# A mixture-of-experts layer on one core: in a routed tile, early weight casts ahead of the hidden rows' copies, the next tile's rows ahead of the late weight chunks

## The chip, the cores and the metric

The kernel runs on one core of a Trainium2 chip, as one program. The metric is the device time of one execution in microseconds. Engines are named as in the profile: PE is TensorE (PEld its weight loads), DVE is VectorE, ACT is ScalarE, POOL is GpSimd, and SP is SyncE, which here only starts transfers.

## The reference

The input is 625 rows of 768 floats. Two graph attention layers (GATv2, 20000 edges) come first and are added to the input; the change leaves them alone. What follows, cut to its core, is a mixture of 16 experts, of which expert 0 is applied to every row and three others are chosen for each row:

```python
x = x + gnn(layernorm(x))
xf = layernorm(x)                                   # 625 x 768
probs = softmax(xf @ gate_w + gate_b)               # expert 0 masked out
topv, topi = top_k(probs, 3)
combine[t, topi] += topv;  combine[:, 0] += 1.0
h = gelu(xf @ fc1_w[e] + fc1_b[e])                  # 768 -> 1536, each expert e
h = (h - mean(h)) * rsqrt(var(h) + 1e-5) * ln_w[e] + ln_b[e]
y = h @ fc2_w[e] + fc2_b[e]                         # 1536 -> 768
x = x + sum over e of combine[t, e] * y
```

## The kernel before

The function `mixture` runs tiles of 128 rows. Tiles 0 to 4 hold all rows for expert 0 (the shared tiles, `SHARED` is 5). The tiles from 5 on are routed: each holds rows of one expert, gathered from DRAM by a list of slots that the kernel itself made. In this execution 23 routed tiles follow, 5 to 27, in 15 groups, one group for each expert that has rows. A group has one to four tiles, and its weights are loaded once. Shared tiles are unrolled in Python (`j` is an int there); routed ones run in a loop `Fori(SHARED, end + 1)` on each engine, so that one body serves every routed tile, with conditional blocks (`If(g_next - g == 1)`) for what is done only when the next tile belongs to the next expert.

For a tile j the work is:

- POOL gathers the rows into `xg` (L1367 to L1375): first a DMA of the slot list `slot_idx` (L1371), then the indirect DMA from `token_rows` (L1374).
- PE turns the rows (`turn_tokens`, L1464) into banks 5 and 6. ACT copies them rounded to `xgT_hi` (`copy_tokens`, L1583 and L1584), and DVE subtracts to get the rest, `xgT_lo` (`token_parts`, L1688). A product of full precision is made of three with such halves.
- PE multiplies with w1 (`first_product`, L1479): 6 chunks of 128 rows of w1, 9 matmuls for each chunk.
- DVE adds the bias, ACT applies gelu, DVE normalises (`hidden` on both engines, L1596, L1699 to L1719).
- PE turns the hidden rows (`turn_hidden`, L1490) into banks 5 to 7, and ACT copies them to `hT` (`copy_hidden`, L1606).
- PE multiplies with w2 (`second_product`, L1503), 12 slices of 2 matmuls.
- DVE adds the bias and weighs the rows (`output`, L1728 and L1732), and POOL adds them to the result in DRAM (`add_rows`, L1381).

PE's order in step j is: first product of tile j with chunks 0 to 3, turn of tile j-1's hidden rows, first product with chunks 4 and 5, second product of tile j-1 with slices 0 to 7, turn of tile j+1's gathered rows, second product with slices 8 to 11. Then step j+1 begins.

The weights of w1 for the next expert arrive as raw chunks in three buffers, `w1_in_rows` (`RAW` is 3). ACT casts a chunk to `w1_hi` (`first_part`, L1178, called from `first_parts`), and DVE subtracts it from the raw chunk to get `w1_lo` (`second_part`, L1181, from `second_parts`). Chunks 0 to 2 are `EARLY`, chunks 3 to 5 are `LATE`. A cast waits for the chunk's DMA (`w1_in`) and until PE has used the old chunk (`w1_used`). SP may load a late chunk only when DVE has finished the early chunk in the same buffer (`load_w1`, L1270 to L1275, which waits on `w1_ok`), and an early chunk of the expert after that only when the late one is finished. w2 has no raw buffer; SP loads each of its six pieces once PE has used it (`load_w2`, L1277 to L1282). SP's loads stand in one order: where a group has one tile, the next expert's w1 comes ahead of this group's w2, else behind it.

POOL's order in step j (`tile`, L1395) is also fixed, and each entry waits for its own conditions: spread a bias row over the partitions, add_rows of tile j-2 (which waits for its y, made at the end of the step before), load the ln_b row, spread ln_w, load the fc2_b row, spread ln_b (waits for that row's DMA), load the next tile's first row, the slot list and the gather of tile j+1, spread fc2_b, load the next ln_w row.

Each engine runs its instructions in order, so an instruction that waits holds up those behind it. Semaphores carry the waits between engines. Before the first product, PE waits for `xgT_ok`, `xgT_lo_ok` and `biased`; before `second_product` it waits for `hT_ok`; before `turn_tokens`, for the gather (`xg_in`) and for all three copies of the hidden rows.

Of the kernel before, what the change touches and what calls it, by code (L numbers as in the profile page):

```python
# [52 lines left out]
SHARED = (N + S - 1) // S  # L53
# [1083 lines left out]
def mixture(nc, a, out, moe, sb, dram, bank, x_space, x_rows, ident, eps, before, ones, total_rows):  # L1137
# [47 lines left out]
    with stage(nc) as (ff, sem):  # L1185
# [73 lines left out]
        with nc.Block() as block:  # L1259
# [312 lines left out]
            def _(act):  # L1572
# [46 lines left out]
                        first_part(c).then_inc(w1_hi_ok, 1)  # L1619

                def step(j, again):
                    copy_hidden(j - 1, again)
                    if not isinstance(j, int):
                        g, g_next = group_of(act, j), group_of(act, j + 1)
                        with act.If(g_next - g == 1):
                            first_parts(g_next, EARLY, j + 1)
                        hidden(j)
                        with act.If(g_next - g == 1):
                            first_parts(g_next, LATE, j + 1)
                    elif j + 1 == SHARED:  # L1630
                        first_parts(1, EARLY, j + 1)
                        hidden(j)
                        first_parts(1, LATE, j + 1)
                    else:
                        hidden(j)
                    copy_tokens(j + 1)
                    load_out_slots(j - 1, again)

                act.wait_ge(x_var, 1)
# [17 lines left out]
                for j in range(1, SHARED):  # L1657
                    step(j, j > 1)
# [10 lines left out]
            def _(dve):  # L1669
# [192 lines left out]
                def step(j, again):  # L1862
                    if not isinstance(j, int):
                        g, g_next = group_of(dve, j), group_of(dve, j + 1)
                        with dve.If(g_next - g == 1):
                            second_parts(g_next, EARLY, j + 1)
                        hidden(j, True)
                        with dve.If(g_next - g == 1):
                            second_parts(g_next, LATE, j + 1)
                    elif j + 1 == SHARED:  # L1870
                        second_parts(1, EARLY, j + 1)
                        hidden(j, True)
                        second_parts(1, LATE, j + 1)
                    else:
                        hidden(j, True)
                    if isinstance(j, int) and j + 2 == SHARED:
                        merge()
                    token_parts(j + 1, True)
                    output(j - 1, again)

                def shared_parts(slices):
# [54 lines left out]
```

## Time and profile before

| | |
|---|---|
| time, median of three runs | 2219.34 us (2213.25 to 2223.84) |
| profiled execution | 2216.53 us, span of the core 2214.9 us |
| PE busy | 1819.6 us, 82% of the span |
| DVE busy | 1345.2 us, 61% |
| POOL busy | 875.1 us, 40% |
| ACT busy | 833.4 us, 38% |
| moved by DMA | 253.13 MB, mean 114 GB/s |
| mixture's steps with a routed tile or its preparation | 1389 to 2175 us |

All times in the trace are counted from the start of the span. A busy share is a mean over stages with different limits, and PE's does not tell how well it is used, as a matmul's end is modelled. In the waits, an engine is named with what released it last; a wait in which nothing is late on the profile is put down to "issue". "L1479" is line 1479 of the kernel before.

### The profile page before, as it was taken

Reading aid. Unit: us, or ns where it says so; the run is one execution under the profiler, and the core shown is the slowest. Engines: PE = TensorE matmul, PEld = TensorE weight load, DVE = VectorE, ACT = ScalarE, POOL = GpSimd, SP = SyncE. Lnnn points to the kernel's source line nnn. Section 1 sums busy time; section 2 is a strip of 40 time slices with the busy share of each in tenths; the row PEclk is TensorE's granted clock in tenths of the full one; section 3 lists DMA queues with packets and bytes.
Section 4 is the critical chain, followed back from the end, with each engine's and each line's share of the span. In section 5 each row is a group of like instructions: output and inputs, shape, how many; then the busy total and the mean of one; then the engine's idle time right before and its main releaser. Section 6 shows DMA issues by size and latency. Waiting matters only on the chain. (4 is left out here: it accounts for less than half of the span.)

```text
span 2214.9 us, 35616 instructions
## 1 busy us (share of the span) xinstructions
PE 1819.6 (82%) x8050; PEld 1316.7 (59%) x8051; DVE 1345.2 (61%) x1791; ACT 833.4 (38%) x1837; POOL 875.1 (40%) x887
## 2 busy tenths in 40 slices
PE   0468979999657598999966399999999999998995
PEld 0335557777557456777743267666676665675663
DVE  7986768888779334555533783547334656447542
ACT  0551047777555213333312222425222534324331
POOL 3790026666501103655641245333343333434431
PEclk9999989999877799999987689999999999999998
DMA  9400032111071302211202521576615688646644
GB/s 299 114 0 4 1 79 47 40 40 45 27 181 46 122 0 49 39 38 43 38 19 63 176 84 18 160 262 205 194 31 177 202 289 303 216 153 236 230 159 141
DMA packets 101911, 253.13 MB, mean 114 GB/s; under 512 B 33203, under 2 KB 33961, under 8 KB 101076
## 3 DMA queue, kind: packets, MB, share of 16 engines
q1 hardware_dynamic: 60994, 202.40, 27.3%
q0 software_dynamic: 22144, 21.97, 5.2%
q10 hardware_dynamic: 18720, 28.09, 4.9%
q8 instruction: 30, 0.49, 0.1%
q14 instruction: 23, 0.19, 0.0%
HBM read 221.55 MB, written 32.75 MB: 115 GB/s over the span
## 5 line engine op out<-in xcount | busy, mean ns | idle before, releaser
L1503 PE MATMUL psum<-w,work 128*128 128x384 f32 x1344 | 453.4, 495 | 0.0
L771 POOL DMA_INDIRECT logit_tab<-logit,idx x352 | 339.3, 964 | 247.3 <-issue 115.8
L1503 PEld LDWEIGHTS psum<-w,work 128*128 128x128 f32 x1344 | 258.8, 194 | 173.0 <-issue 10.9
L806 PE MATMUL psum<-fs_hi,pick 125*128 x704 | 250.3, 355 | 56.8 <-ACT pick L852 28.5
L1181 DVE TENSOR_TENSOR w_lo<-w_in_rows,w_hi 128x1536 fp32r<-128x1536 f32 x96 | 175.5, 1880 | 177.5 <-ACT w_hi L1178 167.5
L806 PE MATMUL psum<-fd_hi,pick 125*128 x704 | 255.9, 363 | 0.0
L904 DVE SCALAR_TENSOR_TENSOR relu<-psum,attn_s 128x768 f32<-128x768 f32 x176 | 161.7, 955 | 139.5 <-PE psum L806 131.2
L1365 POOL PARTITION_BROADCAST all_rows<-row x112 | 201.6, 1800 | 113.2 <-DMA row<-in_L_ffn_ln_b 64.0
L806 PE MATMUL psum<-fd_lo,pick 125*128 x704 | 239.8, 341 | 0.0
L806 PE MATMUL psum<-fs_lo,pick 125*128 x704 | 239.5, 340 | 0.0
L806 PEld LDWEIGHTS psum<-fs_hi,pick 125*128 125x128 f32 x704 | 133.6, 190 | 111.6 <-issue 93.6
L1606 ACT COPY work<-psum 128x512 f32<-128x512 f32 x84 | 43.8, 595 | 392.4 <-PE psum L1490 392.4
L852 ACT ACTIVATE pick<-away 125x512 fp32r<-125x512 f32 x176 | 111.3, 632 | 204.4 <-PE psum L806 173.0
L880 DVE SCALAR_TENSOR_TENSOR relu<-psum,attn_s 128x1536 f32<-128x1536 f32 x88 | 154.4, 1755 | 43.6 <-ACT relu L840 24.5
L656 PE MATMUL psum<-weights,xT 128*125 128x384 f32 x480 | 165.6, 503 | 10.9 <-DMA weights<-in_L_gnn_Wos 6.9
L1479 PE MATMUL psum<-w_hi,xgT_hi 128*128 128x512 f32 x504 | 157.3, 421 | 20.7 <-DVE xgT_lo L1688 14.9
L1381 POOL DMA_INDIRECT total_rows<-y,out_idx x28 | 46.7, 1667 | 321.2 <-DVE y L1732 308.9
L806 PEld LDWEIGHTS psum<-fd_hi,pick 125*128 125x128 f32 x704 | 133.4, 189 | 44.9 <-issue 4.1
L1479 PE MATMUL psum<-w_lo,xgT_hi 128*128 128x512 f32 x504 | 149.3, 405 | 0.0
L1479 PE MATMUL psum<-w_hi,xgT_lo 128*128 128x512 f32 x504 | 148.8, 404 | 0.0
L1178 ACT CAST w_hi<-w_in_rows 128x1536 fp32r<-128x1536 f32 x96 | 137.0, 1472 | 29.0 <-DMA w_in_rows<-in_L_ffn_fc_w 17.9
L1699 DVE TENSOR_TENSOR work<-psum,all_rows 128x512 f32<-128x512 f32 x84 | 52.6, 681 | 143.3 <-PE psum L1479 143.3
(318 smaller groups left out, 3016.5 us busy)
## 6 DMA issues: line engine op xcount, KB each, us to landing
w_in_rows<-in_L_ffn_fc_w SPq DMA_DIRECT2D x96, 768.0 KB, 6.5
w<-in_L_ffn_fc_w SPq DMA_DIRECT2D x96, 768.0 KB, 6.1
rows<-row_tab ACTq DMA_DIRECT2D x92, 256.0 KB
logit_tab<-absent SPq DMA_DIRECT2D x5, 2187.5 KB
pair<-logit_tab SPq DMA_DIRECT2D x5, 2187.5 KB
logit_tab<-logit,idx POOLq DMA_INDIRECT x352
weights<-in_L_gnn_W1s SPq DMA_DIRECT2D x1, 2304.0 KB
weights<-in_L_gnn_W1d SPq DMA_DIRECT2D x1, 2304.0 KB
```

The costliest lines, as they stand in the source:

```text
L656: last = nc.tensor.matmul(half_bank(m)[0:P, 0:HALF], xT[:, kk, t * P:(t + 1) * P], weights[:, c, kk, h * HALF:(h + 1) * HALF], start=(kk = ...
L771: nc.gpsimd.indirect_dma_start(logit_tab[k], bass.IndirectOffsetOnAxis(ap=idx[:, u:u + 1], axis=0), logit[:, u, :], None).then_inc(scatter ...
L806: last = nc.tensor.matmul(psum[0:EB, to + lo:to + hi], pick[:, i, v, side * EB:(side + 1) * EB], parts[side][half][:, bass.ds(tiles[2 * (i ...
L852: nc.scalar.activation(pick[:, i].rearrange("p v e -> p (v e)"), away[:, i % 2, :], ACT.Relu, scale=-1.0, bias=1.0).then_inc(pick_ok, 1)
L880: nc.vector.scalar_tensor_tensor(out=relu[:, i, :].rearrange("p (v d) -> p v d", v=2), in0=psum[0:EB, 3 * (i % 2) * 512:3 * (i % 2) * 512 ...
L904: last = nc.vector.scalar_tensor_tensor(out=relu[:, i, v * D:(v + 1) * D], in0=psum[0:EB, at:at + D], scalar=0.0, in1=attn_s[:, 1, :], op0 ...
L1178: return nc.scalar.copy(w1_hi[:, c, :], w1_in_rows[:, c % RAW, :])
L1181: return nc.vector.tensor_tensor(w1_lo[:, c, :], w1_in_rows[:, c % RAW, :], w1_hi[:, c, :].bitcast(F32), ALU.subtract)
L1365: nc.gpsimd.partition_broadcast(all_rows[:, n * FF:n * FF + width], row[:, n % 2, 0:width]).then_inc(spread, 1)
L1479: last = nc.tensor.matmul(bank[b][:], part_x[:, c, :], part_w[:, c, b * 512:(b + 1) * 512], start=(c == 0 and n == 0), stop=(c == KD - 1 a ...
L1503: last = nc.tensor.matmul(bank[3 + b][:, 0:HALF], hT[:, c, :], w2[:, c, b * HALF:(b + 1) * HALF], start=(c == 0), stop=(c == KF - 1))
L1699: nc.vector.tensor_tensor(h[:, b * 512:(b + 1) * 512], bank[b][:], all_rows[:, b * 512:(b + 1) * 512], ALU.add).then_inc(biased, 1)
```

## The change

In ACT's `step`, the casts of the next expert's early chunks move ahead of `copy_hidden(j - 1)`, in routed tiles and in the last shared one. `copy_tokens(j + 1)` moves ahead of the casts of the late chunks. In DVE's `step`, `token_parts(j + 1)` moves ahead of the subtractions of the late chunks. In the other shared tiles the order stays as it was (`merge` belongs to tile 3 alone). No instruction, wait or buffer is added or removed.

```diff
@@ -1619,21 +1619,25 @@
                         first_part(c).then_inc(w1_hi_ok, 1)
 
                 def step(j, again):
-                    copy_hidden(j - 1, again)
                     if not isinstance(j, int):
                         g, g_next = group_of(act, j), group_of(act, j + 1)
                         with act.If(g_next - g == 1):
                             first_parts(g_next, EARLY, j + 1)
+                        copy_hidden(j - 1, again)
                         hidden(j)
+                        copy_tokens(j + 1)
                         with act.If(g_next - g == 1):
                             first_parts(g_next, LATE, j + 1)
                     elif j + 1 == SHARED:
                         first_parts(1, EARLY, j + 1)
+                        copy_hidden(j - 1, again)
                         hidden(j)
+                        copy_tokens(j + 1)
                         first_parts(1, LATE, j + 1)
                     else:
+                        copy_hidden(j - 1, again)
                         hidden(j)
-                    copy_tokens(j + 1)
+                        copy_tokens(j + 1)
                     load_out_slots(j - 1, again)
 
                 act.wait_ge(x_var, 1)
@@ -1865,17 +1869,19 @@
                         with dve.If(g_next - g == 1):
                             second_parts(g_next, EARLY, j + 1)
                         hidden(j, True)
+                        token_parts(j + 1, True)
                         with dve.If(g_next - g == 1):
                             second_parts(g_next, LATE, j + 1)
                     elif j + 1 == SHARED:
                         second_parts(1, EARLY, j + 1)
                         hidden(j, True)
+                        token_parts(j + 1, True)
                         second_parts(1, LATE, j + 1)
                     else:
                         hidden(j, True)
-                    if isinstance(j, int) and j + 2 == SHARED:
-                        merge()
-                    token_parts(j + 1, True)
+                        if j + 2 == SHARED:
+                            merge()
+                        token_parts(j + 1, True)
                     output(j - 1, again)
 
                 def shared_parts(slices):
```

## Rows read from the trace of the kernel before

**Rows 1.** The page's chain that ended last: shares by engine
```profile
PE 23%; DMA 6%; issue 4%; DVE 4%; ACT 1%; POOL 1%; ACTq 0%; POOLq 0%; DVEq 0%; SPq 0%
```

**Rows 2.** Busy time by stretch: span, engines' busy (instructions), clock, DMA, GB/s; all, undisturbed
```profile
1389.32:2174.97 785.65, 746.85 (x2883) 517.60 (x2882) 417.20 (x450) 296.74 (x354) 297.24 (x263) 0.97 0.62 203
...
1614.37:1644.41 30.04, 30.04 (x122) 21.11 (x121) 11.39 (x15) 7.11 (x11) 13.04 (x11) 1.00 0.14 27
```

**Rows 3.** The same, sum of six steps with an expert change, turn in time
```profile
sum 195.21, PE 182.43 PEld 126.31 DVE 123.80 ACT 92.96 POOL 76.86; mean PE 30.40 PEld 21.05 DVE 20.63 ACT 15.49 POOL 12.81
```

**Rows 4.** The same, sum of five last tiles of experts with several tiles
```profile
sum 175.98, PE 160.95 PEld 109.36 DVE 114.51 ACT 77.54 POOL 63.94; mean PE 32.19 PEld 21.87 DVE 22.90 ACT 15.51 POOL 12.79
```

**Rows 5.** The same, one of the four consecutive single-tile steps, and their sum
```profile
1847.08:1881.26 34.18, 31.95 (x122) 21.77 (x121) 20.91 (x21) 15.57 (x17) 12.78 (x11) 0.95 0.86 300
...
sum 140.03, PE 129.05 PEld 88.59 DVE 84.37 ACT 62.24 POOL 48.71; mean PE 32.26 PEld 22.15 DVE 21.09 ACT 15.56 POOL 12.18
```

**Rows 6.** The same, sum of the nine steps without an expert change
```profile
sum 274.43, PE 274.42 PEld 193.34 DVE 94.52 ACT 64.00 POOL 107.72; mean PE 30.49 PEld 21.48 DVE 10.50 ACT 7.11 POOL 11.97
```

**Rows 7.** Waits from 1389 to 2175 us: us in total, times, longest
```profile
PE psum L1464 <- DMA work<-token_rows,slot_idx: 23.9, 9, 3.1
...
PE psum L1479 <- DVE xgT_lo L1688: 14.9, 10, 2.8
```

**Rows 8.** Chain of waits in an undisturbed step: start, us, what
```profile
1614.83 8.39 PE psum L1479 x36
...
1628.73 10.32 PE psum L1503 x32
...
1639.05 0.66 PE psum L1464 x6
```

**Rows 9.** Timeline around a first product that waited: start, us, operation
```profile
1670.71 5.09 DVE L1181 TENSOR_TENSOR w_lo<-w_in_rows,w_hi 128x1536 fp32r<-128x1536 f32 x3
...
1672.00 0.58 ACT L1583 CAST xgT_hi<-psum 128x512 fp32r<-128x512 f32 x1
...
1675.72 1.02 DVE L1688 TENSOR_TENSOR xgT_lo<-psum,xgT_hi 128x512 fp32r<-128x512 f32 x2
...
1676.97 1.45 PE L1479 MATMUL psum<-w_hi,xgT_hi 128*128 128x512 f32 x3 [2.06 <-DVE xgT_lo L1688]
```

**Rows 10.** Chain of waits, the first product behind that wait
```profile
1676.97 10.21 PE psum L1479 x36
```

**Rows 11.** Groups from 1389 to 2175 us, the cast of w1
```profile
L1178 ACT CAST w_hi<-w_in_rows 128x1536 fp32r<-128x1536 f32 x90 | 128.2, 1472 | 17.4 <-issue 10.9 <-DMA w_in_rows<-in_L_ffn_fc_w 6.3
```

**Rows 12.** Timeline of a multi-tile expert's last step, starting at 1708.38 us
```profile
1717.78 1.56 ACT L1606 COPY work<-psum 128x512 f32<-128x512 f32 x3 [13.13 <-PE psum L1490]
...
1720.12 4.22 ACT L1178 CAST w_hi<-w_in_rows 128x1536 fp32r<-128x1536 f32 x3 [0.78 <-issue]
...
1721.73 6.55 DVE L1181 TENSOR_TENSOR w_lo<-w_in_rows,w_hi 128x1536 fp32r<-128x1536 f32 x3 [10.98 <-ACT w_hi L1178]
...
1730.34 1.03 POOL L1374 DMA_INDIRECT work<-token_rows,slot_idx  x1 [4.76 <-DMA slot_idx<-slot_token]
```

**Rows 13.** DMAs issued at 1711.0, 1712.8 and 1730.3 us: KB, us to landing
```profile
w_in_rows<-in_L_ffn_fc_w SPq DMA_DIRECT2D x1, 768.0 KB, 10.1
...
row<-in_L_ffn_ln_b POOLq DMA_DIRECT2D x1, 6.0 KB, 8.7
...
work<-token_rows,slot_idx POOLq DMA_INDIRECT x1, 5.6
```

**Rows 14.** DMA issued at 1629.7 us, in the undisturbed step
```profile
work<-token_rows,slot_idx POOLq DMA_INDIRECT x1, 4.0
```

**Rows 15.** DMAs issued at 1853.3 and 1864.1 us, single-tile step from 1847.08
```profile
w_in_rows<-in_L_ffn_fc_w SPq DMA_DIRECT2D x1, 768.0 KB, 8.2
...
work<-token_rows,slot_idx POOLq DMA_INDIRECT x1, 9.8
```

## The prediction

> **What bounds the kernel now.** I call the stretch from one tile's first product to the next one's a step, and give times inside a step from its start. First the chain of work that ended last: the largest part by engine is TensorE, and DMA is next [rows 1]. The mixture's 24 steps from the last shared tile on take 785.65 us, and TensorE is busy for 746.85 of them [rows 2]. A step with no expert change costs 30.04 us and has no gap [rows 2]. So 24 such steps would take 720.96, and 64.7 us of this stretch is excess; that is all that a reordering here can win. The step boundaries are where the 54 matmuls of L1479 start. The sums by kind of step show where the excess lies:
> - six steps with an expert change in which the turned rows are ready in time: 195.21 - 6 x 30.04 = 15.0 us [rows 3];
> - five last tiles of experts with several tiles: 175.98 - 150.20 = 25.8 us [rows 4];
> - four experts with one tile that follow on another expert with one tile: 140.03 - 120.16 = 19.9 us [rows 5];
> - the nine plain steps: 274.43 - 270.36 = 4.1 us [rows 6].
>
> Then the waits of TensorE in this stretch: two kinds, the xgT_lo wait ahead of the first product (14.9 us) and the gathered rows' wait ahead of the turn (23.9 us) [rows 7]. That is 38.8 of 64.7 us; the rest is TensorE at a lower clock behind such a wait. After the wait of 2.06 us the first 36 matmuls take 10.21 us [rows 10], against 8.39 undisturbed [rows 8]; with the slower first instructions of the undisturbed case counted, the step costs 31.4 against 30.04, or 1.36 us more. In such a step the granted clock is 0.95 over the whole, as in the line of [rows 5]: for some 3 us it is 1.2 instead of 2.4 GHz. Five steps show this slow start: the three in [rows 6]'s sum that take 31.4, and two in [rows 5]'s.
>
> **Part 1: DVE and ACT take the next rows ahead of the late chunks.** Before, DVE does three subtractions of late chunks (5.09 us) and only then the two of xgT_lo (1.02 us), and TensorE starts the next first product right behind these, 2.06 us late [rows 9]. The turn is done at 25.3 us in a step (1639.05 + 0.66 - 1614.4) [rows 8]. In the new order ACT copies then (0.58 us [rows 9] and a shorter one, 1.0 in all) until 26.4, and DVE is through with xgT_lo at 27.3. TensorE needs it at 30.0. So the wait goes whole, with 2.7 us to spare, and so does the low clock behind it: 15.0 + 5 x 1.36 = 21.8 us.
> What is late next are the late chunks. ACT had cast them while it waited for the turn; now it waits first, then casts 3 x 1.472 us and DVE subtracts 3 x 1.7 us ([rows 11] for the cast, 5.09 for three of [rows 9] for the subtraction). They end at 26.4 + 1.5 + 5.1 = 33.0, 3 us into the next step, where the third late chunk is wanted 12 us later: covered. If that cover were gone, each us would cost one. Behind them on DVE is output(j-1), which moves from about 31 to 33: y comes 2 us later against TensorE than undisturbed. Who waits is POOL: add_rows, then the row loads, slot_idx and the gather, in this order. In a step with free DMA the gather takes 4.0 us [rows 14] and there is room for those 2 us; in a loaded one POOL's chain waits for a row that lands at 12.9 us anyway (below), so it is not lengthened. I take zero; the bound is 2 us in each of nine steps. SP's loads of the expert after next wait for the late subtractions too, 1.6 us later than before; behind a single-tile expert they queue behind the last w2 chunk anyway.
>
> **Part 2: early chunks ahead of the copies of the turned hidden rows.** Now ACT copies at 1717.78 and casts from 1720.12 on, 11.7 us into the step that starts at 1708.38, while DVE stands idle for 10.98 us for these casts [rows 12]. New, a cast starts as its chunk lands and has been used. The first early chunk lands near 7 us in, so the first subtraction ends at 10 instead of 15 us, and SP issues the late chunks' loads some 5 us earlier, as it waits for nothing else. Three early subtractions end at about 16 instead of 20 us; gelu and normalisation follow earlier, off TensorE's path.
> The price: the copies wait for the third early chunk. In a multi-tile expert's last step it is issued at about 1711.0 and lands 10.1 us later [rows 13], at 12.7 us in; cast until 14.2, first copy until 14.8. The second product is due at 14.4 (1628.73 - 1614.4 [rows 8]). So it waits 0.4; the other four such steps have their third chunk up to 1.2 us later, and I take 0.9. In the consecutive single-tile steps SP issues the third chunk 6.2 us in (1853.3 - 1847.1) and it lands 8.2 us later [rows 15], at 14.3; copy at 16.4; TensorE waits 2.0 us. In the six steps of [rows 3] SP issues the third early chunk behind the last late subtraction of the step before, which in the new order ends 3 us in; even at the 8.2 us of [rows 15] it lands at 11.2, and the room is 14.4 - 1.5 - 0.6 = 12.3 us. Nothing is added.
> The gain: the gather. Today it starts 22 us in, under the late chunks' loads, and takes 5.6 us where free DMA takes 4.0 [rows 13, 14]; in the single-tile step it takes 9.8 us [rows 15]. Its slot list waited for 4.76 us [rows 12]. Chunks at one per about 2.5 us (the third early chunk at 12.7) bring the late ones down at about 15, 18 and 20.5 us. The slot list, issued at 16.5, lands by 20.5, the gather by 21.4 + 4.0 = 25.4, and the turn, wanted at 24.6 plus the 0.9 just lost, waits hardly at all. It waited 2.9 us with the low clock after it. So the five multi-tile steps keep 0.9 + 0.4 us each, 6.5 of 25.8. In the four single-tile ones w2's loads run beside the gather (I take 5.5 us, by the 5.6 of [rows 13]): slot list issued 17.3, landed 21, gather landed 27.3, wanted at 24.6 + 2.0. Each keeps 2.0 + 0.7, and I add 1.2 for a clock that falls in most of them: 3.9, or 15.6 in all, of 19.9 - 2.7 = 17.2.
>
> The Trainium skill ("DMA: Bandwidth & Descriptors", section on queues, rings and completion order) has two rules here that pull apart. One is that a DMA engine takes turns between queues by packet. By it a 6 KB row would not wait for whole chunks of another queue, moving the chunks would free little, and the second rival below would be the outcome. The other is that a semaphore's increment lands only behind every earlier write of its engine, across queues. The trace has the ln_b row landing 8.7 us after issue, at 1721.5, beside the third chunk at 1721.1 [rows 13]: that fits the second rule, which is the one that the gain here agrees with.
>
> **The sum.** Excess today 64.7; new 0 (six steps and their successors) + 6.5 + 15.6 = 22.1; gain 42.6 us. The profiled execution was 2216.5 us (span 2214.9), 2.8 under the median of 2219.3. So 2219.3 - 42.6 = 2177 us.
>
> **The rivals.**
> 1. All of the excess goes: the gather lands in time everywhere and the waits ahead of the second product stay near zero. 2219.3 - 64.7 = 2155. Against it: the third chunk's landing at 12.7 and 14.3 us is not moved by the change. Chance 0.10.
> 2. The gather stays as late as now, since its 16 engines are only busy at another time and w2's loads follow at once. Then part 1 alone pays, 21.8 us. The new waits ahead of the second product either hide in the turn's wait (2197.5) or add to it, 5 x 0.9 + 4 x 2.0 = 12.5 (2210). For it: the DMA share of 0.86 in a single-tile step [rows 5]. Chance 0.17.
> 3. Slower: ACT stands at an early cast while finished turned rows wait behind it, in the nine steps of [rows 4, 5], and the wait is long enough to drop the clock. Price: if the third chunk lands 1.5 us later than now, (0.9 + 1.5 + 1.36) x 5 + (2.0 + 1.5 + 1.36) x 4 = 38 us, with the gather no better, less 21.8: +16, or 2236. It decides from a mean new wait (clock included) of 21.8 / 9 = 2.4 us a step. Against it: what is issued ahead of the third chunk does not change. Chance 0.08.
> 4. The change does not bite: ACT's conditional block costs as much at its new place, or the late order only swaps which engine is awaited. Within 5 us of 2219. The xgT_lo wait behind 5.09 us of subtractions speaks against it. Chance 0.05.
>
> **How the numbers follow.** The forecast has 0.60, with its own bounds 2165 (rival waits at their least) to 2197 (2 us more in each of nine steps). The range 2160 to 2209 leaves out most of rival 1, rival 3 and rival 4, and an edge of rival 2: about 0.2. Runs of this kernel differ by up to 0.5% (11 us), which is about what a measurement can tell. Faster by more: 0.60 + 0.10 + nearly all of rival 2 = 0.84; within: rival 4 and an edge of rival 2, with some of the forecast's tail, 0.09; slower 0.07.
>
> **What would show it.** In the profile after, the wait of L1479 on xgT_lo is gone, and the start at 10.21 us with it. DVE's idle time ahead of the early subtractions falls, and SP's issues of late chunks come 5 us earlier in a step. ACT's casts wait on w_in_rows' DMA, and TensorE gets a new wait of L1503 on ACT's copies, 0.5 to 2.5 us in nine steps. The wait of L1464 falls from 23.9 to some 5 us. The prediction is wrong if L1464's wait stays above 15 us, if the new wait passes 2.4 us on average, or if xgT_lo is still awaited because the turn is late.

## The result and the profile after

The changed kernel takes 2198.7 us (median of 19 runs, 2193.0 to 2214.7) against 2219.1 of the kernel before beside it: a ratio of 0.9919, 95% interval 0.9904 to 0.9934. It is faster, by 0.8%, but by less than half of what was forecast: some 18 to 20 us in place of 43. The profiled execution has a span of 2200.3 us and takes 2201.9.

The page's line of busy times has hardly moved, as no work was added or removed.

```profile
PE 1813.9 (82%) x8050; PEld 1315.5 (60%) x8051; DVE 1344.1 (61%) x1791; ACT 833.6 (38%) x1837; POOL 882.3 (40%) x887
```

Busy time by step, with the same columns and in the same groups as [rows 3 to 6]: the sum of the six steps with an expert change whose turn had been in time; of the five last tiles of experts with several tiles; one of the four consecutive single-tile steps and their sum; step 21, a plain one, and the nine plain ones' sum.

```profile
sum 192.26, PE 182.88 PEld 127.43 DVE 121.94 ACT 93.07 POOL 82.94; mean PE 30.48 PEld 21.24 DVE 20.32 ACT 15.51 POOL 13.82
...
sum 156.74, PE 151.96 PEld 105.20 DVE 90.40 ACT 75.40 POOL 64.47; mean PE 30.39 PEld 21.04 DVE 18.08 ACT 15.08 POOL 12.89
...
1763.12:1799.34 36.22, 33.05 (x122) 22.45 (x121) 20.75 (x22) 15.54 (x18) 12.93 (x11) 0.91 0.86 283
...
sum 144.31, PE 131.60 PEld 89.20 DVE 83.25 ACT 62.13 POOL 52.20; mean PE 32.90 PEld 22.30 DVE 20.81 ACT 15.53 POOL 13.05
...
1933.08:1967.82 34.74, 31.65 (x122) 22.11 (x121) 13.06 (x17) 7.49 (x12) 11.55 (x11) 0.95 0.40 117
...
sum 275.45, PE 272.36 PEld 191.48 DVE 120.68 ACT 66.29 POOL 105.24; mean PE 30.26 PEld 21.28 DVE 13.41 ACT 7.37 POOL 11.69
```

Against 30.04 us a step, the excess is now 12.0, 6.5, 24.2 and 5.1 us, 47.8 in all. Before it was 15.0, 25.8, 19.9 and 4.1, in all 64.7. The forecast was 0, 6.5, 15.6 and 0. So the multi-tile steps came out as worked out, and 25.7 us are missing in the three others. Of this, 4.7 lie in step 21 alone, which has no expert change and ran without a gap before.

TensorE's waits in this stretch (us in total, times, longest), and ACT's new one:

```profile
ACT w_hi L1178 <- DMA w_in_rows<-in_L_ffn_fc_w: 149.1, 41, 13.9
...
PE psum L1503 <- ACT work L1606: 16.4, 9, 3.3
...
PE psum L1464 <- DMA work<-token_rows,slot_idx: 13.6, 8, 3.6
```

The wait on xgT_lo of [rows 7] is gone, and no first product starts at the low clock. The wait of the turn fell from 23.9 to 13.6 us instead of to 5. The second product waits nine times for ACT's copies, 16.4 us in all, for ACT now waits for early chunks (149.1 us, nearly all of it time in which it had been waiting for something else).

The timeline of step 16 (single-tile, starts at 1763.12) shows what happens in the four longest steps. Columns: start, us, engine, line, operation, and in brackets the idle time before it and what ended it.

```profile
1768.04 14.73 SPq L1274 DMA_DIRECT2D w_in_rows<-in_L_ffn_fc_w  x6
...
1769.71 1.01 POOL L1355 DMA_DIRECT2D row<-in_L_ffn_ln_b  x1
...
1778.94 1.79 POOL L1365 PARTITION_BROADCAST all_rows<-row  x1 [5.32 <-DMA row<-in_L_ffn_ln_b]
...
1779.94 1.55 ACT L1606 COPY work<-psum 128x512 f32<-128x512 f32 x3
...
1780.65 13.33 PE L1503 MATMUL psum<-w,work 128*128 128x384 f32 x32 [3.17 <-ACT work L1606]
...
1782.26 0.57 POOL L1371 DMA_DIRECT2D slot_idx<-slot_token  x1 [0.29 <-issue]
...
1787.58 1.43 POOL L1374 DMA_INDIRECT work<-token_rows,slot_idx  x1 [4.75 <-DMA slot_idx<-slot_token]
...
1793.82 0.82 PE L1464 MATMUL psum<-ident,work 128*128 128x128 f32 x6
```

SP issues the next expert's first early chunk at 1768.0, POOL's load of the ln_b row goes out at 1769.7, and the row is there at 1778.9 only; then come the slot list and the gather. ACT's copies begin at 1779.9, behind the third early cast, and the second product at 1780.65, 17.5 us into the step instead of 14.2. Its 32 matmuls take 13.33 us in place of 10.32 in [rows 8]: the granted clock of this step is 0.91, so for some 6 us it is 1.2 instead of 2.4 GHz.

TensorE does not wait for the gather in this step: the turn at 1793.82 follows the slow matmuls without a gap. The four steps of this kind together have 12.4 us of waiting for the copies, 0.3 us of waiting for the gather, and slow matmuls for nearly all of the rest of their 24.2 us. The gather lands 28.8 to 29.8 us in and the turn begins at 29.8 to 30.9, so its lateness is hidden behind the held copies here.

Step 21 shows the gather's lateness where nothing hides it, first in the kernel before (starts at 1946.31) and then in the changed one (starts at 1933.08):

```profile
1947.84 0.62 DVE L1732 TENSOR_SCALAR y<-y,out_idx 128x768 f32<-128x768 f32 x1
...
1961.95 0.57 POOL L1371 DMA_DIRECT2D slot_idx<-slot_token  x1 [3.25 <-issue]
...
1963.31 13.92 SPq L1281 DMA_DIRECT2D w<-in_L_ffn_fc_w  x6
...
1964.83 1.02 POOL L1374 DMA_INDIRECT work<-token_rows,slot_idx  x1 [2.31 <-DMA slot_idx<-slot_token]
...
1970.64 0.82 PE L1464 MATMUL psum<-ident,work 128*128 128x128 f32 x6
```

```profile
1937.01 0.62 DVE L1736 TENSOR_SCALAR y<-y,out_idx 128x768 f32<-128x768 f32 x1
...
1950.28 18.61 SPq L1281 DMA_DIRECT2D w<-in_L_ffn_fc_w  x6
...
1950.98 0.57 POOL L1371 DMA_DIRECT2D slot_idx<-slot_token  x1 [3.25 <-issue]
...
1955.74 1.02 POOL L1374 DMA_INDIRECT work<-token_rows,slot_idx  x1 [4.19 <-DMA slot_idx<-slot_token]
...
1960.86 1.54 PE L1464 MATMUL psum<-ident,work 128*128 128x128 f32 x6 [3.09 <-DMA work<-token_rows,slot_idx]
```

Before, y is ready 2.1 us into the step, the slot list goes out at 15.6 us and the first w2 piece 1.4 us after it; the list is there when POOL has waited 2.3 us. After, y is ready at 4.5 us, and the slot list goes out at 17.9, now 0.7 us behind the first w2 piece: POOL waits 4.2 us for it, and the turn is awaited for 3.1 us. The delay of 2.4 us in y became one of 4.1 in the gather's landing (23.7 to 27.7 us in).

The six steps with an expert change lose their 12.0 us to the same wait and the low clock behind it, in the four of them where y is late (4.3 to 4.6 us in). There the slot list goes out 15.9 to 16.9 us in, still ahead of w2's first piece (17.2), but behind the late chunks, which part 2 moved from 15.2 us and later to 8.1 to 13.9. It takes 3.2 to 4.5 us to land, where it took 1.9 to 2.0. In the plain steps 9, 13, 19 and 25 y is just as late (4.5 to 4.6 us in), and they have no gap.

### The profile page after: what moved, and what is told of

It reads as the page before. It is cut to its first block and busy times, and to the rows that moved or that the text cites. A ratio compares the mean times of both kernels' runs of the same rounds, so it can differ in the third digit from the quotient of the medians.

```text
span 2200.3 us, 35616 instructions
## 1 busy us (share of the span) xinstructions
PE 1813.9 (82%) x8050; PEld 1315.5 (60%) x8051; DVE 1344.1 (61%) x1791; ACT 833.6 (38%) x1837; POOL 882.3 (40%) x887
## 5 line engine op out<-in xcount | busy, mean ns | idle before, releaser
L1503 PE MATMUL psum<-w,work 128*128 128x384 f32 x1344 | 455.6, 498 | 16.4 <-ACT work L1606 16.4
L1365 POOL PARTITION_BROADCAST all_rows<-row x112 | 209.7, 1872 | 115.2 <-DMA row<-in_L_ffn_ln_b 66.1
L806 PEld LDWEIGHTS psum<-fs_lo,pick 125*128 125x128 f32 x704 | 134.7, 191 | 8.3
L806 PEld LDWEIGHTS psum<-fd_lo,pick 125*128 125x128 f32 x704 | 134.4, 191 | 8.6
```

The lines of the kernel that those rows point to most:

```text
L806: last = nc.tensor.matmul(psum[0:EB, to + lo:to + hi], pick[:, i, v, side * EB:(side + 1) * EB], parts[side][half][:, bass.ds(tiles[2 * (i ...
L1365: nc.gpsimd.partition_broadcast(all_rows[:, n * FF:n * FF + width], row[:, n % 2, 0:width]).then_inc(spread, 1)
L1503: last = nc.tensor.matmul(bank[3 + b][:, 0:HALF], hT[:, c, :], w2[:, c, b * HALF:(b + 1) * HALF], start=(c == 0), stop=(c == KF - 1))
```

## The experiments

All were timed beside the kernel before on the same chip; a ratio is to that kernel's runs. Theory A, formed on the two readings above: y is late behind the late subtractions, and POOL's chain with it. Theory B: the loads, moved by part 2, do it, or the held copies.

**Each part alone.** First part 1 (copies stay ahead of the early casts):

```diff
                         with act.If(g_next - g == 1):
                             first_parts(g_next, EARLY, j + 1)
-                        copy_hidden(j - 1, again)
```

with `copy_hidden` put back ahead of that block.

> Part 1 alone: ACT and DVE take the next rows ahead of the late chunks, while ACT's early casts stay behind the hidden rows' copies. Theory A (the shortfall comes from y: it now waits behind the late subtractions, is ready 4.5 us into the next step instead of 1.4 to 2.4, and POOL's chain up to the gather is late by as much): the xgT_lo wait of 15 us goes, but the turn's wait, 23.9 us before, grows to some 30, and the kernel gains no more than 12 us on the one before (2207 to 2222). Theory B (y's time is harmless; the gather is late only where weight loads run beside it, and part 2 moves these loads): here the loads are not moved, the turn's wait stays near 24 us, and the whole 21.8 us of part 1 is won (about 2197).

Measured: 2221.2 us, ratio 1.002 (1.000 to 1.004). Part 1 alone wins nothing. The wait on xgT_lo is gone, and the turn's wait took its place, growing by 22 us where A had expected 6:

```profile
PE psum L1464 <- DMA work<-token_rows,slot_idx: 46.0, 15, 9.0
```

Then part 2 alone: the early casts move, the late chunks stay ahead of the next rows on both engines.

```diff
                         hidden(j)
-                        copy_tokens(j + 1)
                         with act.If(g_next - g == 1):
                             first_parts(g_next, LATE, j + 1)
+                        copy_tokens(j + 1)
```

and the same with `token_parts` on DVE.

> Part 2 alone: ACT's early casts go ahead of the hidden rows' copies, but the late chunks stay ahead of the next rows on ACT and DVE, as before the change. Theory A: y is not held up. The late subtractions start at about 24 us into a step instead of 26, end at 29.3, and xgT_lo at 30.4, so the wait of the next first product is under 1 us. The turn's wait outside the four consecutive single-tile steps, 16.7 us of excess in the changed kernel, falls to under 6; time 2185 to 2192, at or below the changed kernel's 2199. Theory B: part 2 causes the turn's waits in the light steps by moving the loads, so they stay, and the time is at or above the changed kernel's, about 2200 to 2206.

Measured: 2186.3 us, ratio 0.9846 (0.9823 to 0.9869), 12 us below the changed kernel. Part 2 moves the loads here too, and the turn's wait is 2.8 us; so part 2 by itself does not make it, as A said. And xgT_lo is hardly awaited, although the late chunks are ahead of it: with the early subtractions done sooner, the late ones end in time.

```profile
PE psum L1503 <- ACT work L1606: 16.1, 9, 3.3
...
PE psum L1479 <- DVE xgT_lo L1692: 3.5, 4, 1.1
...
PE psum L1464 <- DMA work<-token_rows,slot_idx: 2.8, 4, 1.4
```

So the win is all part 2's, and part 1 as written takes some of it back.

**y in time.** The changed kernel with two late chunks ahead of the next rows, on ACT and likewise on DVE:

```diff
+                        with act.If(g_next - g == 1):
+                            first_parts(g_next, LATE[:2], j + 1)
                         copy_tokens(j + 1)
                         with act.If(g_next - g == 1):
-                            first_parts(g_next, LATE, j + 1)
+                            first_parts(g_next, LATE[2:], j + 1)
```

> The changed kernel, with two of the three late chunks cast and subtracted ahead of the next rows and only the third behind them. Theory A: DVE has 3.5 us idle there, so the two are free, y is ready about 2.4 us into the next step again, POOL's ln_b row is issued at 4.4 us instead of 6.6, and the turn's waits in light steps (16.7 us of excess) fall under 4. The hold of the second product in the four consecutive single-tile steps stays. About 2185. Theory B: within 3 us of the changed kernel, 2196 to 2202.

Measured: 2179.7 us, ratio 0.9822 (0.9799 to 0.9845), better than A's number. The held copies stay, most of the turn's wait goes:

```profile
PE psum L1503 <- ACT work L1606: 15.2, 9, 3.1
...
PE psum L1464 <- DMA work<-token_rows,slot_idx: 3.5, 6, 1.5
```

In its step 16 (starts at 1759.27) POOL's row load now goes out half a us ahead of the first early chunk, and the slot list at 14.3 us in; in the changed kernel the row load was 1.7 us behind the chunk, and the list went out at 19.1: 4.8 us for a y that was 2.2 us later.

```profile
1763.69 1.01 POOL L1355 DMA_DIRECT2D row<-in_L_ffn_ln_b  x1
...
1764.19 13.69 SPq L1274 DMA_DIRECT2D w_in_rows<-in_L_ffn_fc_w  x6
...
1773.57 0.57 POOL L1371 DMA_DIRECT2D slot_idx<-slot_token  x1 [0.29 <-issue]
...
1776.01 10.58 PE L1503 MATMUL psum<-w,work 128*128 128x384 f32 x32 [2.38 <-ACT work L1606]
```

But TensorE's 3.1 us in this step do not come from the earlier slot list, as it did not wait for the gather before (0.2 us now). The third early chunk lands at 14.6 us in place of 15.4, so the copies are held for 2.4 us in place of 3.2, and the 32 matmuls behind them take 10.58 us in place of 13.33. In the four single-tile steps the third chunk lands at 14.2 to 15.2 us, two of the four run without slow matmuls, and the excess is 14.6 us in place of 24.2. In the light steps (the six with an expert change and step 21) it is 2.3 in place of 16.7, and that is the gather.

**The copies not held.** The third early chunk behind the copies, in the changed kernel and in the one with two late chunks ahead:

```diff
                         with act.If(g_next - g == 1):
-                            first_parts(g_next, EARLY, j + 1)
+                            first_parts(g_next, EARLY[:2], j + 1)
                         copy_hidden(j - 1, again)
+                        with act.If(g_next - g == 1):
+                            first_parts(g_next, EARLY[2:], j + 1)
```

> The changed kernel, with the third early chunk cast behind the hidden rows' copies and the first two ahead of them. The wait of the second product on ACT's copies (16.4 us in nine steps) goes. Theory A: in the four consecutive single-tile steps the gather would land only 29 to 30 us in in any case, since its chain starts with a late y, so they keep about 5 us of excess each and only the five multi-tile steps gain, some 0.9 us each: about 2194. Theory B (these four steps are long because of the held copies and the low clock behind them): their 24 us of excess fall to some 8, and the time to about 2180.

> Two late chunks ahead of the next rows, and the third early chunk behind the hidden rows' copies. With y in time the held copies are what is left: in the run with two late chunks ahead, the second product starts 0.8 to 3.2 us late in nine steps, and these steps have 26 us of excess less 2.5. Theory A (lateness of y was the main fault, the held copies come second): they go too, the four single-tile steps keep some 2 us each for the gather, and the time is 2166 to 2174, below the 2180 of two late chunks alone, although the same edit alone gained nothing over the changed kernel. Theory B (holding the copies is harmless, since the gather is late by as much): 2177 to 2183.

Measured: 2206.0 us, ratio 0.9944 (0.9922 to 0.9966), and 2182.2 us, ratio 0.9830 (0.9807 to 0.9854). Both numbers of A are missed: the first is no better than the changed kernel (neither theory's number), and the second is the same as without the edit, which is what B had for it. The waits of the two, in this order:

```profile
PE psum L1464 <- DMA work<-token_rows,slot_idx: 36.9, 11, 7.3
...
PE psum L1503 <- ACT work L1606: 3.5, 3, 1.7
```

```profile
PE psum L1464 <- DMA work<-token_rows,slot_idx: 15.7, 10, 3.4
...
PE psum L1503 <- ACT work L1606: 4.5, 5, 1.5
```

The second product's wait went as meant, from 16.4 to 3.5 us and from 15.2 to 4.5, and the turn's wait grew by as much or more. As long as the gather is late, a held copy costs little; the two waits hide each other.

**y late and nothing else.** On the kernel with two late chunks ahead, three reductions on DVE between the third late chunk and y:

```diff
                             second_parts(g_next, LATE[2:], j + 1)
+                            nc.vector.bn_stats(idle[:, 0, :], x_space[:, 0:512])
+                            nc.vector.bn_stats(idle[:, 1, :], x_space[:, 0:512])
+                            nc.vector.bn_stats(idle[:, 2, :], x_space[:, 0:512])
```

> Two late chunks ahead of the next rows, and three extra reductions on DVE (0.68 us each, results unused) between the third late chunk's subtraction and the bias and scale that make y. The loads of weights keep their times; only y comes 2.0 us later, in steps with an expert change. Theory A: POOL's chain is late by as much, the turn's waits come back, and of the 19 us between the changed kernel and two late chunks alone some 10 to 15 are lost: 2189 to 2195. Theory B (two late chunks ahead helps because SP's loads of the next early chunks start sooner): 2178 to 2183, like two late chunks alone.

Measured: 2189.8 us, ratio 0.9892 (0.9869 to 0.9915), as A said, but not in A's way. y came only 0.6 us later in the single-tile steps (0.1 to 2.1 in others; DVE had some time left), not 2.0. Of the 10 us, the traces put 7.7 in the four single-tile steps, and TensorE waits for the gather in none of these. What is later there is again the third early chunk, issued at the same time: it lands at 15.4 to 15.8 us in place of 14.2 to 15.2, the copies are held for 3.2 to 3.6 us, and all four steps have slow matmuls. So late y holds the copies, through a weight load that lands later. The same steps show the slot list's delay too, hidden behind this wait. In step 16 (starts at 1754.17) the row load goes out at 1759.21, now 0.1 us behind the first chunk's load and not 0.5 ahead of it, and the slot list leaves at 17.0 us in instead of 14.3.

```profile
1759.09 14.68 SPq L1275 DMA_DIRECT2D w_in_rows<-in_L_ffn_fc_w  x6
...
1759.21 1.02 POOL L1356 DMA_DIRECT2D row<-in_L_ffn_ln_b  x1
...
1771.19 0.57 POOL L1372 DMA_DIRECT2D slot_idx<-slot_token  x1 [0.29 <-issue]
```

A second transfer moves with y: that of `add_rows` itself, 128 rows, which goes out ahead of the row load on POOL's queue, 3.2 us in without the reductions and 3.8 with them (in the changed kernel 5.4). The first early chunk goes out at 4.9 in all three. Its time from issue to landing in step 16, first without the reductions, then with them:

```profile
total_rows<-y,out_idx POOLq DMA_INDIRECT x1, 5.6
...
total_rows<-y,out_idx POOLq DMA_INDIRECT x1, 9.0
```

It lands at 8.8 and 12.9 us in, the row at 10.8 and 13.5. That this transfer, running beside the chunks, makes the third one late fits these runs, but none moves it alone, so it is not shown.

**Traffic.** The changed kernel with an eighth of w2's columns (it leaves out the rest, so it does not compute the layer):

```diff
-                        sp.dma_start(w2[:, 2 * c:2 * c + 2, :], fc2_w[bass.ds(e, 1), c * 256:(c + 1) * 256, :]
+                        sp.dma_start(w2[:, 2 * c:2 * c + 2, 0:96], fc2_w[bass.ds(e, 1), c * 256:(c + 1) * 256, 0:96]
```

> The changed kernel, but of w2 only the first 96 of 768 columns are loaded for the routed experts, so the output is not the reference's. Tests what the w2 loads do to the steps. If the third early chunk lands at 15.3 us in the four consecutive single-tile steps because w2's last chunks stand ahead of it, it lands at about 12.5 now, the second product starts under 1 us late, and the gather takes 4 us instead of 5 to 6. Theory A: the light steps keep part of their wait, since y is as late as before; excess falls from 47.5 to 10 to 20, time 2163 to 2175. Theory B (traffic alone makes the gather late): excess under 5, time 2155 to 2160.

Measured: 2178.8 us, ratio 0.9832 (0.9806 to 0.9858). The light steps' excess falls from 16.7 to 6.2 us though y is as late as before, and step 21 keeps 0.5 us: over half of their loss needs late y and w2's loads together. The multi-tile steps have no excess at all. But in the single-tile steps the third early chunk still lands at 15.1 to 15.3 us, and their excess is 22.5 us. So w2's bytes are not what makes it late there (y is late here too), and both theories' numbers are missed.

**SP earlier.** Between w2's last piece and the next early chunk SP reads four table values, 3.8 us. Its loop was written so that it reads them ahead of w2's pieces, with the order of the transfers unchanged (not shown: the reads of `e_after` and `before_after` at the loop's head, and the load for the second group ahead of the loop, where the first has one tile). This in the changed kernel, in the one with two late chunks ahead, and in that one with the third early chunk behind the copies:

```diff
                 with sp.Fori(1, groups) as g:
                     ...
-                    with sp.If(before_next - before == 1):
-                        load_w1(e_next, g + 1)
-                        load_w2(e, before)
-                    with sp.Else():
-                        load_w2(e, before)
-                        load_w1(e_next, g + 1)
+                    load_w2(e, before)
+                    with sp.If(before_next - before != 1):
+                        load_w1(e_next, g + 1)
+                    with sp.If(before_after - before_next == 1):
+                        load_w1(e_after, g + 2)
```

> The changed kernel, with SP's loop written so that the four table values which it reads between w2's last piece of one expert and w1's first chunk of the next but one (3.8 us) are read ahead of w2's pieces. The order of the transfers is the same. In the run with thin w2 the third early chunk still landed at 15.1 to 15.3 us in the four consecutive single-tile steps, so SP's late issue (4.9 to 6.2 us in), not w2's traffic, should be what holds the hidden rows' copies there. Theory A: the chunks are issued 3 us earlier, the third lands near 12.5, the second product starts under 1 us late, and the four steps' 24 us of excess fall to 10 to 16, where y's lateness and w2's traffic still keep the gather late: 2186 to 2192. Theory B (the landing is set by bandwidth in the step): chunks issued earlier land no earlier, 2196 to 2202.

> Two late chunks ahead of the next rows, and SP's table values read early. Both causes are taken away: y is in time, and the third early chunk of the single-tile steps comes 2 to 3 us earlier than its 14.2 to 15.2. Theory A: their 14.6 us of excess fall to 4 to 7, and the time is 2168 to 2174. Theory B: 2178 to 2183, as with two late chunks alone.

> As the run before, and the third early chunk behind the hidden rows' copies. With two late chunks ahead this edit gained nothing, since the turn's wait grew by what the held copies gave back (15.7 us against 3.5). Theory A (a held copy and a late gather hide each other, and the later third chunk makes the gather late): no gain, 2170 to 2177. Theory B (noise between two chips hid a gain of some 4 us): 2164 to 2169.

Measured: 2217.1 us, ratio 0.9995 (0.9977 to 1.0013); 2196.8, ratio 0.9899 (0.9874 to 0.9923); 2202.8, ratio 0.9920 (0.9894 to 0.9946). All three are 17 to 21 us slower than the same kernel without this edit, and neither theory's number is met in any of them. The second one's step 16 (starts at 1752.69):

```profile
1754.54 17.38 SPq L1274 DMA_DIRECT2D w_in_rows<-in_L_ffn_fc_w  x6
...
1757.11 1.01 POOL L1357 DMA_DIRECT2D row<-in_L_ffn_ln_b  x1
...
1766.90 2.98 POOL L1367 PARTITION_BROADCAST all_rows<-row  x1 [5.89 <-DMA row<-in_L_ffn_ln_b]
...
1771.41 0.57 POOL L1373 DMA_DIRECT2D slot_idx<-slot_token  x1 [0.29 <-issue]
```

The chunk goes out 1.9 us in, as meant, and the third lands at 14.6 us, hardly earlier. But POOL's row load, issued at 4.4 us as in the kernel with two late chunks ahead, is now behind three chunks instead of ahead of them. It lands at 14.0 instead of 10.8 us, and the slot list goes out at 18.7 instead of 14.3. Here y is in time and the gather is late. This rules out A as the whole account, and it gives theory C: what counts for the gather is whether POOL's loads go out ahead of SP's large ones. y's lateness matters in that it moves them behind. Of the added excess in this kernel, 15.7 of 17.3 us lie in the four single-tile steps, and in the third kernel 19.0 of 20.6. In the first, whose row load was behind the chunks already, only 3.5 of 19.1 us lie there; why its other steps became longer is open.

**The row load ahead of y.** The row's load needs nothing of y. Moved, it goes out in the step before, ahead of y, of `add_rows`' transfer and of the chunks at once:

```diff
                     spread_row(j, 0, again)
-                    if add:
-                        add_rows(j - 2)
                     load_row(j, 2, j, True)
+                    if add:
+                        add_rows(j - 2)
```

in the changed kernel, in the one with two late chunks ahead and the third early one behind the copies, in the kernel before, and in the one with two late chunks ahead:

> The changed kernel, with POOL's load of the ln_b row issued ahead of add_rows, so that it no longer waits for y. Theory C (formed on the runs so far): what y's lateness costs is a place in the queue. SP issues the next expert's early chunks 4.9 to 6.2 us into a consecutive single-tile step. POOL's row load goes out at 4.4 us when y is in time and lands ahead of them (slot list issued at 14.3 us); at 5.0 to 6.6 us it lands behind them (17 to 19.2 us), although y itself is only 0.6 to 2.2 us later. With the row ahead the slot list goes out at 14.8 us in these steps and at about 12.5 us in the five multi-tile ones, late y or not; the turn's waits (13.6 us) nearly go, and the hold of the copies with its low clock (24 us in the four steps, 5 in the five) stays: excess about 31 us, time 2180 to 2187. Theory A (y itself sets the chain's time): the chain keeps its other parts behind y, the slot list stays at 17 us or later in the single-tile steps, 2194 to 2202.

> The ln_b row's load ahead of add_rows, two late chunks ahead of the next rows, and the third early chunk behind the hidden rows' copies. Theory C: the last edit gained nothing so far because the held copies and the late gather hid each other. With the gather free of the chunk loads it shows: no wait of the second product, the turn's wait under 6 us, excess under 10 us, 2155 to 2166. Theory A: 2176 to 2184, as without the row's move.

> The kernel before the change, with POOL's load of the ln_b row ahead of add_rows. Theory C (the row's place in the queue): the slot list goes out at 11.2 us in all steps, some 5 us earlier in the five multi-tile ones, and the gather starts at 14 to 15, ahead of the late chunks' loads (15 to 20 us) but partly beside them. The turn's wait falls from 23.9 to under 8 us, the xgT_lo wait of 15 us and more stays or grows, since the late subtractions then end last in every step with an expert change: 2198 to 2208. Theory A: nothing changes where y is in time, 2213 to 2222.

> The ln_b row's load ahead of add_rows and two late chunks ahead of the next rows, but all three early casts ahead of the hidden rows' copies. Theory C: the only excess left is the held copies, 0.8 to 1.9 us in five steps and 2.2 to 3.2 us with a low clock in part of the four, in all 15 to 20 us: 2166 to 2172, some 8 us above the kernel with the third cast behind the copies. Theory B (the held copies are hidden): 2158 to 2163, like that kernel.

Measured, in this order: 2194.2 us, ratio 0.9884 (0.9866 to 0.9902); 2160.4, ratio 0.9727 (0.9706 to 0.9749); 2212.9, ratio 0.9990 (0.9975 to 1.0005); 2170.2, ratio 0.9795 (0.9769 to 0.9821). TensorE's waits in the four, in this order:

```profile
PE psum L1503 <- ACT work L1606: 18.1, 9, 3.1
...
PE psum L1464 <- DMA work<-token_rows,slot_idx: 7.5, 5, 2.1
```

```profile
PE psum L1464 <- DMA work<-token_rows,slot_idx: 3.4, 2, 2.3
...
PE psum L1479 <- DVE xgT_lo L1698: 2.2, 3, 0.8
...
PE psum L1503 <- ACT work L1606: 1.9, 3, 0.8
```

```profile
PE psum L1479 <- DVE xgT_lo L1688: 38.8, 15, 2.8
```

```profile
PE psum L1503 <- ACT work L1606: 14.2, 9, 3.2
...
PE psum L1464 <- DMA work<-token_rows,slot_idx: 2.1, 2, 1.4
```

In the first the slot list goes out at 13.4 to 14.2 us in the single-tile steps instead of 19, with y as late as ever, and at 11.2 in the multi-tile ones. That is C's claim. But the time gains only some 7 us (4.5 by the medians), misses C's number, and lies at the lower edge of A's: the second product waits 18.1 us for its copies. In the single-tile steps the third early chunk lands at 15.1 to 15.3 us and the copies are held for 3.0 to 3.1, as before the move, so what holds them is not the row load's place. In the second nothing hides anything any more, and it is as C said: 9.9 us of excess are left, and the kernel is 2.7% faster than the one before. In the third the turn is never awaited, and the wait on xgT_lo grows from 14.9 to 38.8 us: the same kernel time, with the one wait in place of the other. C had foreseen the growth, but its number was 5 us lower at least; A's, 2213 to 2222, is met to 0.1 us, though its claim that nothing changes is not. The fourth shows the price of held copies once the gather is free: 10 us between it and the second, as C said.

These four runs do not tell whether the chunks hold up the row load itself or the `add_rows` transfer in front of it. The slot list does, as no large transfer of POOL's is under way beside it. In the kernel before, seven slot lists of this stretch went out with no weight load under way and the next 768 KB load less than 0.4 us behind. The five issued 0.2 us ahead of it took 4.2 to 4.5 us to land, the one issued 0.3 us ahead 2.9, the one issued 0.4 us ahead 2.2; those with more than that, 1.9 to 2.0.

## Why the prediction was wrong

- **The wait on xgT_lo goes, with the low clock behind it.** Right: it is gone from the waits. But the 21.8 us that it was to bring did not come; part 1 alone has a ratio of 1.002.
- **"I take zero; the bound is 2 us in each of nine steps", for y behind the late subtractions.** This step failed. The delay itself was well sized (y ready at 4.5 us against 2.4), and so was who waits. What was wrong is that room was looked for in the time of POOL's chain only, and not in what its transfers would now run beside. The argument was that a loaded step waits for a row that lands at 12.9 us in any case, and a light one has 2 us to spare. Plain steps other than step 21 do have them. In the light steps the slot list falls behind the late chunks (in step 21 behind w2's first piece) and the turn waits: 12.0 us in the six steps, 4.7 in step 21. In the single-tile steps the row lands at 15.4 to 15.7 us and not at 12.9; its load had left ahead of all three early chunks in two of the four and leaves behind all of them now. TensorE does not see that, but the copies below.
- **The copies held by the third early chunk.** Right in the multi-tile steps (6.5 us of excess forecast, 6.5 measured). In the single-tile ones the wait was 2.9 to 3.3 us in place of 2.0, as the third chunk landed at 15.0 to 15.5 us in place of 14.3, and the slow matmuls cost 1.8 to 3.1 us in place of 1.2. This makes 24.2 us in place of 15.6; the term of 0.7 for the gather came out as 0.3 us in one step of four. That "what is issued ahead of the third chunk does not change" holds for SP's queue and not for POOL's: with y in time (two late chunks ahead) the chunk lands at 14.2 to 15.2 us, and with y 0.6 us late at 15.4 to 15.8. Neither fewer w2 bytes nor the row's place moved it by more than 0.4 us.
- **The gather is freed by the earlier late-chunk loads.** Right where y is in time: the five multi-tile steps, and part 2 alone, where the turn's wait is 2.8 us.
- **The rivals.** The second (part 1 pays, the gather does not) has the time, 2197.5 to 2210 us, but for the wrong reason: it is part 2 that pays. The third (ACT holds finished rows) was there in the four steps. None of them had the mechanism that took the most: late y, and through it a change of order between two engines' queues. With y in time (two late chunks ahead) the excess is 26.0 us, against 22.1 forecast.
- **The weighing of the two queue rules.** The row load in step 16 lands 9.0 us after issue, at 1778.7, within 0.3 us of the third early chunk. This fits the rule in the Trainium skill ("DMA: Bandwidth & Descriptors", queues, rings and completion order) that a semaphore's increment lands behind every earlier write of its DMA engine, across queues. But it does not single this rule out, and neither did the row at 1721.5 in the prediction: in both cases `add_rows`' own transfer, in front of the row on POOL's queue, landed 0.2 us before it (1778.5 and 1721.3). The rule was used for what the change would gain, and the question which of POOL's transfers would change sides was not asked.

The sum of the parts, in excess us (forecast, measured): six steps 0, 12.0; multi-tile 6.5, 6.5; single-tile 15.6, 24.2; plain 0, 5.1. The difference of 25.7 us is the shortfall, 22 to 25 us by the times, within the spread of the runs.

## What to carry to other kernels

When work is moved, ask of every small transfer whose issue it delays not only by how much, but which large transfers it will now stand behind or run beside. Crossing them put the slot list off by 2.7 to 4.8 us here where the row load went out 0.6 to 2.2 us later. Then ask of each such delay whether an engine waits for it: in the four longest steps the late gather cost nothing, and a chunk that landed about a us later did. Where two waits hide each other (held copies and a late gather, xgT_lo and the turn), an edit that removes one shows no gain until the other is gone too, so such edits are tried together as well as alone. And put a transfer that needs nothing ahead of the wait that it happens to stand behind: the row's load, two late chunks early and one early chunk late made 2160.4 us out of 2198.7.

## What the runs showed of the hardware

- A small load (the slot list) with no weight load under way landed after 1.9 to 2.2 us when the next 768 KB load, on another queue, followed 0.4 us later or more, and after 4.2 to 4.5 us when it followed 0.2 us later.
- A 6 KB load behind `add_rows`' 128 rows on its own queue landed after 6.4 us when issued 0.5 us ahead of the first of three 768 KB loads on another queue; issued 0.4 us behind the third one, after 9.0 us, 0.3 us after the third chunk. The gather starts some 5 us earlier in the first case.
- The transfer of `add_rows` landed 5.6 us after an issue 1.7 us ahead of the first such load, and 9.0 us after an issue 1.1 us ahead of it.
- SP needs 3.8 us from w2's last piece to the next expert's first chunk, for four table reads and branches. Taking them off this path in the kernel with two late chunks ahead made it slower by 17 us, nearly all in the steps where the chunks then left ahead of POOL's row load.
- In the kernel with two late chunks ahead, waits of TensorE of 2.4 and 3.1 us were followed by 32 matmuls at full clock (10.58 us), and waits of 2.1 and 2.3 us by 32 matmuls in 12.28 us; in the changed kernel one of 3.2 us was followed by 13.33 us. The price of a wait is not a fixed function of its length.
